# Order of the direct products in the first block, and the last add of the last quadrant

**Profile.** The page is one execution under the profiler, slowest core; times in us unless marked ns, Lnnn a source line. Parts: engine busy times, 40 slices in busy tenths (PEclk is TensorE's granted clock), DMA queues, the critical chain, the costliest instruction groups (busy, mean ns, idle before and its releaser), DMA issues.

```text
span 1210.1 us, 18556 instructions; the slowest of 8 cores (1196.7 to 1210.1 us)
## 1 busy us (share of the span) xinstructions
PE 1176.3 (97%) x6806; PEld 1000.9 (83%) x6806; DVE 637.3 (53%) x764; ACT 262.2 (22%) x365; POOL 133.1 (11%) x84
## 2 busy tenths in 40 slices
PE   4989989999999999999999999999999999999998
PEld 4878778887888888888888888888888888888887
DVE  5757567777851345565762154565565244534241
ACT  2012225320001224431001113542000112353100
POOL 0000000044220000003420000002422000000231
PEclk9999999999999999999999999999999999999999
DMA  6374784454774574454566476345466448446441
GB/s 178 126 258 130 179 250 160 149 210 147 229 240 157 151 247 139 122 193 139 169 180 242 140 209 191 123 129 199 143 192 185 137 135 257 141 128 202 141 139 53
DMA packets 73943, 206.85 MB, mean 171 GB/s; under 512 B 8960, under 2 KB 19712, under 8 KB 73856
## 3 DMA queue, kind: packets, MB, share of 16 engines
q1 hardware_dynamic: 72672, 205.61, 54.3%
q10 hardware_dynamic: 1184, 0.07, 0.1%
HBM read 172.09 MB, written 33.55 MB: 170 GB/s over the span
## 4 chain that ended last, share of the span: by engine, by line
PE 91%; DMA 4%; DVE 2%; SPq 1%; DVEq 1%; issue 1%; POOLq 0%; ACT 0%; ACTq 0%
PE psC L447 35%; PE psB L447 24%; PE psA L447 23%; PE psX L465 2%; PE psZ L487 2%; PE psY L475 2%; DMA rr<-p 1%; DMA rbuf<-rr 1%; PE psX L520 1%; PE psZ L493 1%; DVEq L860 1%; DMA xbuf<-xin 1%; SPq L306 1%; SPq L297 0%; DMA ring<-w_raw 0%
## 5 line engine op out<-in xcount | busy, mean ns | idle before, releaser
L447 PE MATMUL psC<-t,ring 128*128 128x256 f32 x2064 | 472.3, 382 | 9.6 <-DVE vtbuf L714 5.0
L447 PEld LDWEIGHTS psC<-t,ring 128*128 128x128 f32 x2064 | 391.5, 191 | 71.0 <-issue 18.6
L447 PE MATMUL psB<-t,ring 128*128 128x256 f32 x688 | 158.4, 384 | 0.0
L447 PEld LDWEIGHTS psB<-t,ring 128*128 128x128 f32 x688 | 130.6, 192 | 21.7 <-issue 4.0
L447 PE MATMUL psA<-xnbuf,ring 128*128 128x256 f32 x608 | 137.9, 380 | 0.0
L447 PEld LDWEIGHTS psA<-xnbuf,ring 128*128 128x128 f32 x608 | 114.6, 190 | 15.8 <-issue 0.7
L958 ACT COPY s1buf<-psA 128x512 f32<-128x512 f32 x43 | 25.2, 585 | 437.4 <-PE psA L447 348.2
L738 DVE TENSOR_TENSOR c22buf<-s1buf,psC 128x512 f32<-128x512 f32 x43 | 29.6, 688 | 143.6 <-PE psC L447 143.2
L1109 POOL TENSOR_TENSOR rbuf<-rbuf,xrbuf 128x512 f32<-128x512 f32 x8 | 10.1, 1266 | 861.0 <-DVE rbuf L731 861.0
L726 DVE TENSOR_TENSOR u2buf<-s1buf,psC 128x512 f32<-128x512 f32 x43 | 29.6, 688 | 133.8 <-PE psC L447 132.0
L447 PE MATMUL psB<-xnbuf,ring 128*128 128x256 f32 x304 | 68.7, 379 | 0.0
(11 more groups left out here) (183 smaller groups left out, 1230.2 us busy)
## 6 DMA issues: line engine op xcount, KB each, us to landing
ring<-w_raw SPq DMA_DIRECT2D x132, 512.0 KB, 4.2
ring<-w_sum SPq DMA_DIRECT2D x132, 512.0 KB, 4.0
w_sum<-ring SPq DMA_DIRECT2D x44, 512.0 KB, 4.4
rbuf<-rr SPq DMA_DIRECT2D x32, 256.0 KB, 6.9
xrbuf<-xin SPq DMA_DIRECT2D x16, 512.0 KB, 7.5
yout<-rbuf SPq DMA_DIRECT2D x32, 256.0 KB, 4.3
xbuf<-xin SPq DMA_DIRECT2D x6, 1024.0 KB, 9.0
aux<-w_raw SPq DMA_DIRECT2D x11, 512.0 KB, 6.2
```

Of the source, the lines that this page charges most:

```text
L447: mm = T.matmul(out, w[:, 256 * ch + 128 * co: 256 * ch + 128 * co + 128], mov[ch], start=(s in (0, 1, 4) and ch == 0 and co == 0), stop=( ...
```

**Starting point.**

| what | value |
|---|---|
| median of the runs | 1209.53 us |
| the profiled execution's own time | 1211.66 us |
| its span, slowest core (core 3) | 1210.1 us |
| spans of all cores | 1196.7 to 1210.1 us |
| TensorE busy | 1176.3 us, 97% |
| VectorE busy | 637.3 us, 53% |
| ScalarE busy / GpSimd busy | 262.2 us / 133.1 us |
| granted TensorE clock, 45 to 56 us | 1.00 |
| granted TensorE clock, 66 to 72 us | 0.83 |
| DMA share, 45 to 56 us / 66 to 72 us | 0.39 / 1.00 |

**Reference program.**

```python
xn = _layernorm(x, axis=-1)
x = x + _L0_attn_ref(xn, wq, wk, wv, wo, q_norm_w, k_norm_w) \
      + _L0_ffn_ref(xn, W_r, W_k, W_v, mu_r, mu_k)
# attn: 16 heads of 64, 4 K/V heads, RMS norm of q and k, window of 16, ALiBi
# ffn:  sigmoid(xr @ W_r.T) * (square(relu(xk @ W_k.T)) @ W_v.T)
```

**Modification.** The second half of the direct block uses the quadrants in the order A21, A12, A11, A22 instead of A21, A11, A22, A12. The table `seg_done`, which says at which count of `t_seg` a slot is free, and VectorE's two copies out of `psX` follow that order: K before V. In the very last block of the last tile, VectorE adds U2 to the output buffer after segment 4 and the last product from PSUM after segment 6; GpSimd's add of that quadrant is gone, and the store waits for VectorE.

```diff
-DIRECT = [(0, 0), (2, 0), (1, 1), (3, 1), (2, 0), (0, 0), (3, 1), (1, 1)]
+DIRECT = [(0, 0), (2, 0), (1, 1), (3, 1), (2, 0), (1, 1), (0, 0), (3, 1)]
...
-    return {0: 5, 2: 7, 5: 6}.get(o, 0) if o < SEG else o + 1
+    return {0: 6, 2: 5, 5: 7}.get(o, 0) if o < SEG else o + 1
...
+                elif (t, j, m, n) == (NT - 1, J_O + 1, 0, 1):
+                    SY.wait_ge(v_last, 1)
...
                         V.wait_ge(t_seg, 6)
+                        V.tensor_copy(K3[:, :, HW:KW], psX[:, 0:512].rearrange("p (c t) -> p c t", c=2)).then_inc(v_c22, 1)
+                        V.wait_ge(t_seg, 7)
                         V.tensor_copy(VT3[:, 0, HW:KW], psX[:, 512:768]).then_inc(v_c21, 1)
                         V.tensor_copy(VT3[:, 1, HW:KW], psX[:, 768:1024]).then_inc(v_c12, 1)
-                        V.wait_ge(t_seg, 7)
-                        V.tensor_copy(K3[:, :, HW:KW], psX[:, 0:512].rearrange("p (c t) -> p c t", c=2)).then_inc(v_c22, 1)
...
+                    if bi == NB * NT - 1:
+
+                        dst = out_view(j, 0, 1)
+                        V.wait_ge(g_x, 8 * NT)
+                        V.tensor_tensor(dst, dst, U2V, op=ALU.add)
...
+                elif bi == NB * NT - 1:
+                    dst = out_view(j, 0, 1)
+                    V.tensor_tensor(dst, dst, B3, op=ALU.add).then_inc(v_last, 1)
...
+                            if bi == NB * NT - 1 and (m, n) == (0, 1):
+                                break
```

More of the change, by code:

```diff
@@ L244, in build_program @@
         g_stage, g_x = sem("g_stage"), sem("g_x")
+        v_last = sem("v_last")
         def sync_program(SY):
```

**After the run.** Faster: a run takes 0.61% less time than it did.

| | before | after |
|---|---|---|
| median of the runs | 1209.53 us (1207.62 to 1288.01, 5 runs) | 1202.13 us (1199.84 to 1359.65, 5 runs) |
| ratio, 95% interval | | 0.9939 [0.9926, 0.9952] |
| profiled execution's own time / its span | 1211.66 / 1210.1 us (core 3) | 1200.63 / 1199.1 us (core 5) |
| spans of the cores | 1196.7 to 1210.1 us | 1189.5 to 1199.1 us |

The kernel is 7.4 us or 0.6% faster, clear of the measurement's spread and well within 2%.

A forecast was written before the change was run, and what follows sets the result against it. The prediction took the kernel as bound by TensorE, busy 97% of the span. Start 6.9 us and end 1.3 us summed to 8.2 us, 1209.5 to 1201.3 us; it named 1201.5 us, range 1198 to 1206.5.

The forecast's parts named there:

- the wait of 5.00 us goes whole: Start, block 1: with the A22 load issued earlier, TensorE's idle wait of 5.00 us before its matmuls disappears entirely.
- with about 1.3 us to spare: Start: TensorE's operands are ready at 58.0 us, about 1.3 us before it finishes its previous segment at 59.35.
- into a quieter stretch: Start: the next tile's residual loads, queued behind the A22 load, move ahead with it to a quieter time; no size given.
- The clock term of 1.93 us: Segment behind TensorE's pause: it took 5.38 us instead of 3.45 at a lowered clock; without the pause 1.93 us goes.
- The end, 1.3 us: Before the final store: VectorE's own add writes the output, the last GpSimd add of 1.29 us goes, 1.3 us less.
- what comes later shifts as a whole: After the start: the rest is paced by TensorE and should move earlier as a whole; no further gain counted.
- The rival of the norm loads: Norm loads, 14.15 us on the chain, meet shifted transfers, take over half longer, give back 9 us: about 1210.5 us.

**Why the prediction was right, and where its terms were off.**

The terms of the prediction add up to a gain of 8.2 us, 1201.3 us; it named 1201.5 us. Measured were 1202.13 us, a gain of 7.4 us; the interval of the ratio puts the gain at 5.8 to 9.0 us. The mechanism was the one forecast; several of its sizes were not, and their errors partly cancel in the sum.

**The main cause** is the issue time of one load. The load of block 1's A22 goes into the ring slot that A12 of block 0 holds until its last direct product. Using A12 as the second of the four products and not as the fourth lets the load go out 7 us earlier; VectorE then makes its sum in time, and neither TensorE's pause (4.5 us in the mean of eight cores) nor the slow matmuls behind it (2.3 us) remain. With the load alone held back until the last product again, and all else of the change kept, the kernel took 1207.7 us beside 1208.5 for the kernel before, ratio 0.9995 [0.9985, 1.0005]. With the order alone and the old end it took 1200.9 us, ratio 0.9943 [0.9929, 0.9958]. With the copies made ahead of the sums in the kernel before, and all loads as they were, TensorE still waited 3.3 to 4.9 us.

**The step that the wait of 5.00 us goes whole** held, to within 0.3 us. Before, TensorE waited 3.7 to 5.4 us on the eight cores; after, the profile prints no such wait on any. On four of the cores the segment still began only behind VectorE's copy of V out of PSUM, 3.55 to 3.75 us after the one before it and not 3.45.

**The step "with about 1.3 us to spare" missed.** The prediction took the load's 4.97 us from issue to the sum's start as it was before, and it sent the transfers behind the load "into a quieter stretch". The load's new stretch was a busier one. From the issue of the A22 load to the start of the sum it took 4.46 us in the mean of eight cores before (3.63 to 5.41), and 6.00 us after (5.30 to 6.41). These are rows of core 5 in both kernels, first before, then after; each names a stretch, and its last three columns are the granted clock, the DMA share and GB/s (ahead of them stands the busy time of PE, PEld, DVE, ACT and POOL):

```profile
49.00:52.00 3.00, 3.00 (x16) 2.64 (x15) 2.35 (x3) 0.00 (x0) 0.00 (x0) 1.00 0.10 42
54.00:55.00 1.00, 1.00 (x6) 0.88 (x5) 0.00 (x0) 0.00 (x0) 0.00 (x0) 1.00 0.50 66
55.00:56.00 1.00, 1.00 (x7) 0.87 (x6) 0.00 (x0) 0.00 (x0) 0.00 (x0) 1.00 0.70 205
56.00:57.00 1.00, 0.99 (x5) 0.53 (x3) 0.00 (x0) 0.00 (x0) 0.00 (x0) 1.00 1.02 397
...
61.00:64.00 3.00, 3.00 (x7) 2.38 (x8) 2.77 (x5) 1.48 (x2) 0.00 (x0) 0.50 0.89 240
```

```profile
45.00:49.00 4.00, 4.00 (x21) 3.56 (x20) 3.75 (x4) 0.29 (x1) 0.00 (x0) 1.00 0.78 275
50.00:51.00 1.00, 1.00 (x6) 0.87 (x5) 0.98 (x1) 0.00 (x0) 0.00 (x0) 1.00 0.19 74
51.00:52.00 1.00, 1.00 (x6) 0.89 (x5) 0.95 (x1) 0.00 (x0) 0.00 (x0) 1.00 0.77 41
52.00:53.00 1.00, 1.00 (x7) 0.87 (x6) 1.00 (x1) 0.00 (x0) 0.00 (x0) 1.00 0.81 139
```

Two things made the load late. The first is what was ahead of it. Before, this core issued it at 53.67 us to idle DMA engines (share 0.10 from 49 to 52 us). After, it is issued at 49.36 us, behind the store of a sum (47.53) and the load of `aux` (45.64), with a share of 0.78 just before; the share falls to 0.19 in the stretch from 50 to 51 us, which reads as the end of the earlier transfers. The second is the rate behind that. In the two stretches from 51 to 53 us the DMA engines were busy 0.77 and 0.81 of the time and moved 41 and 139 GB/s, where from 55 to 57 us before they moved 205 and 397. From these rows each is worth about 1 us of the 2 us that this core's load took longer, which is an estimate. What lowered the rate stays open: the next tile's input is issued 0.4 us behind the load in both kernels, so it alone is no difference between them, and no run here separates the traffic of other cores. The Trainium skill, page "DMA: Bandwidth & Descriptors", section "Queues, rings and completion order", says that each DMA engine consumes the descriptors of a ring in ring order. The trace agrees as far as the first of the two things goes; the low rate behind it is of another kind.

So the spare time was nearly used up: on the slowest core the V copy is done 0.4 us before TensorE wants it, on the four cores named above it is late by 0.1 to 0.3 us, and with the order alone one core had to wait 1.3 us. The 1.3 us forecast as spare are what took up the miss; it cost the measured time almost nothing.

**The clock term of 1.93 us was too small.** The prediction read it from one core, whose segment took 5.38 us in the chain of waits. Measured from its first matmul to the first transpose, where that core has 5.21 us, the segment fell from a mean of 5.76 us to 3.49, so it gave 2.3 us, and 1.7 to 3.1 by core: the core read was one of the two cheapest. The row of 61 to 64 us above shows a granted clock of 0.50 behind a wait of 3.9 us, which is the lower of the two levels, 1.2 GHz. The Trainium skill, page "TensorE: Matmul & The Clock Gate", Part 1, calls the throttled state the default one, which activity lifts. The traces agree in that, from 40 us on and while TensorE had work, the clock fell only behind a pause: on the slowest core before behind pauses of 5.00, 2.24 and 3.87 us, on the slowest after behind one of 3.12.

**The end, 1.3 us, was a little small as well.** From TensorE's last matmul to the end it was 4.81 us before (mean of eight cores) and 3.30 after. With the new end alone the time fell by 1.9 us [0.7, 3.0]. The add left out is 1.29 us; what is above that fits the hand-over from VectorE to GpSimd, which went with it (0.1 us from the end of VectorE's add to the start of GpSimd's).

**The step "what comes later shifts as a whole"** held on the cores that start early: their middle stretch, from the first transpose to TensorE's last matmul, is 1125.96 to 1125.99 us after, and 1125.96 to 1126.10 before. On the four cores that start late, where TensorE's first wait is 9.3 to 10.9 us and not about 7, it is 1127.5 to 1135.8 before and 1128.2 to 1132.9 after. They are the slowest ones and set the time. What they have above the early cores is pauses near 140 to 165 us and slow matmuls behind the longer ones: the slowest core before has 9.8 us more than the early cores, with pauses of 2.24 and 3.87 us there, the slowest after 6.9 us more, with pauses of 3.12 and 1.02. On the late cores alone the wait gave 5.1 us, the segment 2.2 and the end 1.4, 8.7 us in sum, and their middle was 0.7 us longer after (a mean of 1130.9 and not 1130.1 us, in one execution each), which leaves 8.0 us beside the 7.4 measured and inside its interval. Whether the change lengthens their middle stays open: the spread between such cores is larger than the 0.7 us.

**The rival of the norm loads did not come.** The prediction let these loads, 14.15 us on the chain, take over half as long again and give back 9 us. In the first tile the longest of them took 14.2 us from issue to landing before and 12.9 after, over all eight cores, and VectorE's longest wait for one was 6.6 us before and 3.9 after.

**What to carry to other kernels.**

When an engine waits for a copy or a sum, follow VectorE's own wait back. Here the releaser named by the profile was a copy, and its cause was a load held by a ring slot: moving the copies changed the mean wait from 4.5 to 4.1 us, moving the load took it away. Where products may be done in any order, use first the operand whose slot the next critical load needs. An earlier issue meets other traffic, so take the landing time from a stretch as busy as the new one, and count a pause of TensorE with the slow matmuls behind it.

**What the runs showed of the hardware.**

How slow the segment behind a pause is does not follow the length of the pause. In 32 core traces (the kernel before, and the variants with the new end alone, with the load held back, and with the copies ahead of the sums) the waits were 3.3 to 5.9 us, and the 16 matmuls behind took 4.98 to 6.59 us and not 3.45; waits of 3.9 us were followed by 5.22 on one core and by 6.56 on another of the same execution.

Whether a pause costs anything beyond itself does go by its length. In the traces of all eight cores of the six kernels, from 40 us on, TensorE has 89 pauses of 0.8 to 1.83 us, and the granted clock stays at 1.00 behind every one. It has 36 pauses of 2.24 us or more, and the clock falls to 0.50 behind every one; no pause here lies between. These rows are of the changed kernel (core 1), the kernel before (core 3) and the changed kernel (core 5):

```profile
138.77 3.69 PE L450 MATMUL psC<-t,ring 128*128 128x256 f32 x16 [1.83 <-DVE ring L622]
...
146.34 5.38 PE L447 MATMUL psC<-t,ring 128*128 128x256 f32 x16 [2.24 <-DVE ring L619]
...
140.54 5.38 PE L450 MATMUL psC<-t,ring 128*128 128x256 f32 x16 [3.12 <-DVE ring L622]
```

So 0.4 us more of pause came with 1.7 us more of matmuls.

The cores fall in two groups by TensorE's first wait, 6.6 to 7.3 us or 8.4 to 10.9 us, and which core is in which changes from execution to execution. The early ones after the change ended at 1189.5 to 1190.9 us, the late ones at 1195.0 to 1199.1 us; the late ones alone set the measured time.
